# Moving input-gate groups, scan decays and two normalisations in a GRU, state-space, attention and feed-forward kernel

### What is the reference?

```python
# x: (32, 32, 256), cond: (32, 256)
def cell(h, xt):                                  # GRU, 32 steps
    i_r, i_z, i_n = split(xt @ W_ih + b_ih); h_r, h_z, h_n = split(h @ W_hh + b_hh)
    r, z = sigmoid(i_r + h_r), sigmoid(i_z + h_z)
    return (1 - z) * tanh(i_n + r * h_n) + z * h
hs = scan(cell, cond, x)                          # (32, 32, 256)
delta = softplus(hs @ W_delta @ W_dt + b_dt); Bp, Cp = hs @ W_B, hs @ W_C
h_t = exp(-delta * exp(A_log)) * h_{t-1} + delta * Bp * hs     # 16 states a channel
x = x + einsum(h, Cp) + hs * D
xn = x * rsqrt(mean(x * x) + eps) * g_norm * (1 + scale(cond)) + shift(cond)
q, k, v = split(xn @ W_qkv)                       # 16 heads of 16
q, k = rms_norm(q) * g_q, rms_norm(k) * g_k       # over each head
o = softmax(q @ k.T / 4) @ v
z = o + o @ W_out
h = layer_norm(gelu(silu(bitlinear(z, w1, b1))))  # 8-bit activations, ternary weights, 1024 wide
x = x + bitlinear(h, w2, b2)
```

### What was edited?

Five things change together. Input group 1 moves from step 0 to step 1 and group 2 from step 1 to step 4; step 5's presets are made by rows as well. On ScalarE a chunk's decays go ahead of the copy of the step bias, and the parts of the third-last chunk are spread over steps 28 and 29. q and k are computed from x times the modulation (`xm`) without 1/rms; 1/rms and the shift's contribution, now computed for 4 columns (one for each sequence), are put on by VectorE behind the product. The squares for the mean are taken in two parts. In the softmax the exponentials are transposed as they are, TensorE sums them over keys with `one_sel` beside the product with v, and VectorE divides behind both. Some `keep_clock` counts change.

```diff
-        def attended(half):
-
-            return banks[:, HEAD_BANK[half]:HEAD_BANK[half] + 4, 0:32]
+        def attended(half, c0):
+
+            return banks[:, HEAD_BANK[half]:HEAD_BANK[half] + 4, c0:c0 + 32]
 
         def ternary_weight(w):
             return (w1i[:].rearrange("p q c -> p (q c)"), w2i[:].rearrange("p q c -> p (q c)"))[w]
 
+        def shift_of(u):
+            return banks[:, 2, D + u * BL:D + (u + 1) * BL]
...
+        EARLY = CHUNKS[FOURTH][1]
-        INPUT_GATES = {0: 1, 1: 2, 5: 3}
+        INPUT_GATES = {1: 1, 4: 2, 5: 3}
...
+        MAGNITUDES_THIRD = 28
-        PARTS = {CHUNKS[k][1] + 2: k for k in range(THIRD)} | {28: THIRD, 31: SECOND}
+        PARTS = {CHUNKS[k][1] + 2: k for k in range(THIRD)} | {31: SECOND}
...
-                return s == 0 or s - 1 in ENDS or s - 1 in INPUT_GATES or s - 1 in (STEP_WEIGHT, MODULATION)
+                return s < GROUPS or s - 1 in ENDS or s == 6 or s - 1 in (STEP_WEIGHT, MODULATION)
...
-                elif u == 2:
-                    pe.wait_ge(scan_ready[SECOND], nth(SECOND, Q, Q))
                 for q in range(Q):
                     if u < 2 * Q:
-                        pe.matmul(qk_columns(u), qk_weight(q, u), shift[:, q], start=(q == 0 and u % 2 == 0), stop=False,
-                                  skip_group_check=True)
+                        pe.matmul(shift_of(u), qk_weight(q, u), all_b(shift[:, q])[:, :, 0], start=(q == 0), stop=(q == Q - 1), skip_group_check=True)
                     else:
                         pe.matmul(banks[:, V_BANK, 0:D], shift[:, q], w_qkv[:, q, 2 * D:3 * D], start=(q == 0), stop=False,
                                   skip_group_check=True)
+
+            def half_of_qk(half):
+
+                for q in range(Q):
+                    pe.wait_ge(scaled_ready, q + 1)
+                    for u in (2 * half, 2 * half + 1):
+                        mm = pe.matmul(qk_columns(u), qk_weight(q, u), xm[:, q], start=(q == 0 and u % 2 == 0), stop=(q == Q - 1), skip_group_check=True)
+                mm.then_inc(raw_psum, 1)
...
-            for u in (0, 1, 4):
+            for u in range(2 * Q + 1):
                 shift_part(u)
             pe.wait_ge(modT_ready, 1)
             pe.wait_ge(du_ready[LAST], nth(LAST, 1, 1))
-            keep_clock(SPARE_5, 3)
+            keep_clock(SPARE_5, 6)
             pe.wait_ge(fed_ready[LAST], nth(LAST, Q, Q))
             keep_clock(SPARE_5, 3)
-            for u in (2, 3):
-                shift_part(u)
...
-            pe.wait_ge(sq_ready, 1)
+            pe.wait_ge(sq_ready, 2)
...
+            for half in range(Q):
+                half_of_qk(half)
...
-            keep_clock(R_BANK, 3)
-
-            for u in range(2 * Q):
-                if u == 0:
-                    pe.wait_ge(xn_ready, 1)
-                for q in range(Q):
-                    mm = pe.matmul(qk_columns(u), qk_weight(q, u), xn[:, q], start=False, stop=(q == Q - 1),
-                                   skip_group_check=True)
-                if u % 2 == 1:
-                    mm.then_inc(raw_psum, 1)
...
+            pe.wait_ge(xn_ready, 1)
...
-            for event, count in ((sub_ready, 3), (exp_ready, 3), (den_ready, 6)):
+            for event, count in ((sub_ready, 3), (exp_ready, 2)):
                 pe.wait_ge(event, 1)
                 keep_clock(HEAD_BANK[0] + 1, count)
             pe.wait_ge(wmean_ready, 2)
 
-            p_of = pT[:].rearrange("p (h g c) -> p h g c", g=4, h=Q)
+            e_of = pT[:].rearrange("p (h g c) -> p h g c", g=4, h=Q)
+
+            def over_keys(half, c0, value):
+
+                for r in range(4):
+                    for g in range(4):
+                        for e in range(2):
+                            mm = pe.matmul(banks[32 * g:32 * g + 32, HEAD_BANK[half] + r, c0:c0 + 32], value(r, e, half * P + 32 * g),
+                                           e_of[32 * r:32 * r + 32, half, g, 32 * e:32 * e + 32], start=(e == 0), stop=(e == 1))
+                return mm
+
+            pe.wait_ge(halfm_ready, 7)
             for half in range(Q):
                 pe.wait_ge(pT_ready, half + 1)
-                for r in range(4):
-                    for g in range(4):
-                        f = half * P + 32 * g
-                        for e in range(2):
-                            mm = pe.matmul(banks[32 * g:32 * g + 32, HEAD_BANK[half] + r, 0:32], v_sel[32 * r:32 * r + 32, e, f:f + 32],
-                                           p_of[32 * r:32 * r + 32, half, g, 32 * e:32 * e + 32], start=(e == 0), stop=(e == 1))
-                mm.then_inc(pv_psum, 1)
+                over_keys(half, 32, lambda r, e, f: one_sel[32 * r:32 * r + 32, e])
+                over_keys(half, 0, lambda r, e, f: v_sel[32 * r:32 * r + 32, e, f:f + 32]).then_inc(pv_psum, 1)
...
-                pe.wait_ge((oT_ready, pT_ready)[q], (1, Q + 1)[q])
+                pe.wait_ge(oT_ready, q + 1)
...
-                keep_clock(SPARE_BANK, 4)
+                keep_clock(SPARE_BANK, 4 if event is ymx_ready else 5)
...
+            def squares(part):
+
+                act.wait_ge(x2_ready, (FOURTH + 1, len(CHUNKS))[part])
+                at = (slice(0, EARLY), slice(EARLY, T))[part]
+                act.activation(sq[:].rearrange("p q (b t) -> p q b t", b=BL)[:, :, :, at], x2T[:, :, :, at], ACT.Square).then_inc(sq_ready, 1)
...
-                if s in TAKE_STEPS:
-                    act.wait_ge(vT_ready[TAKE_STEPS[s]], nth(TAKE_STEPS[s], 1, 1))
-                    set_step_bias()
...
                     decays(DECAYS[s])
+                if s in TAKE_STEPS:
+                    act.wait_ge(vT_ready[TAKE_STEPS[s]], nth(TAKE_STEPS[s], 1, 1))
+                    set_step_bias()
...
+                if s == MAGNITUDES_THIRD:
+                    magnitudes(THIRD)
+                if s == MAGNITUDES_THIRD + 1:
+                    exponentials(THIRD)
...
-            for i in (4, 5):
-                weight_sum(i)
-
-            act.wait_ge(x2_ready, len(CHUNKS))
-            act.activation(sq[:], x2T[:].rearrange("p q b t -> p q (b t)"), ACT.Square).then_inc(sq_ready, 1)
+            weight_sum(4)
+            squares(0)
+            weight_sum(5)
+            squares(1)
...
-                act.wait_ge(raw_psum, u + 1)
-                act.activation(sq_u[:, u], banks[:, 2 + u, 0:Q * TOK].rearrange("p (q c) -> p q c", q=Q), ACT.Square).then_inc(usq_ready, 1)
+                act.wait_ge(scaled_ready, Q + 2 * u + 2)
+                act.activation(sq_u[:, u], raw[:, u], ACT.Square).then_inc(usq_ready, 1)
...
-            act.wait_ge(pv_psum, 1)
-            act.activation(oT[:, 0].rearrange("p (r c) -> p r c", r=4), attended(0), ACT.Copy).then_inc(oT_ready, 1)
...
-                dve.tensor_tensor(all_b(xn[:, q]), x2T[:, q], mod[:, q].unsqueeze(2).broadcast_to([P, BL, T]), ALU.mult).then_inc(xm_ready, 1)
+                dve.tensor_tensor(all_b(xm[:, q]), x2T[:, q], mod[:, q].unsqueeze(2).broadcast_to([P, BL, T]), ALU.mult).then_inc(scaled_ready, 1)
             dve.wait_ge(rstd_ready, 1)
-            dve.wait_ge(xm_ready, Q)
-            dve.tensor_tensor(xn[:], xn[:], rstd[:].unsqueeze(1).broadcast_to([P, Q, TOK]), ALU.mult).then_inc(xn_ready, 1)
+            for half in range(Q):
+                dve.wait_ge(raw_psum, half + 1)
+                dve.tensor_tensor(raw[:, half], banks[:, 2 + half, 0:2 * TOK].rearrange("p (u c) -> p u c", u=2),
+                                  rstd[:].unsqueeze(1).broadcast_to([P, 2, TOK]), ALU.mult).then_inc(scaled_ready, 1)
+                dve.wait_ge(scaled_ready, Q + 2 * half + 1)
+                by_token = raw[:, half].rearrange("p u (b t) -> p (u b) t", b=BL)
+                dve.tensor_tensor(by_token, by_token, banks[:, 2, D + 2 * half * BL:D + 2 * (half + 1) * BL].unsqueeze(2).broadcast_to([P, 2 * BL, T]),
+                                  ALU.add).then_inc(scaled_ready, 1)
+            dve.tensor_tensor(xn[:], xm[:], rstd[:].unsqueeze(1).broadcast_to([P, Q, TOK]), ALU.mult).then_inc(xn_ready, 1)
...
-            def sums(half):
+            def keys_first(half):
                 dve.wait_ge(exp_ready, half + 1)
-                dve.tensor_reduce(of_heads(den, half), e_heads(half), AX.X, ALU.add).then_inc(den_ready, 1)
-
-            def one_over_sums(half):
-                dve.wait_ge(den_ready, half + 1)
-                dve.reciprocal(of_heads(den, half), of_heads(den, half)).then_inc(inv_ready, 1)
-
-            def probabilities(half):
+                dve.transpose(pT[:, 256 * half:256 * (half + 1)], e_half(half)).then_inc(pT_ready, 1)
+
+            def weighted_mean(half):
+                dve.wait_ge(pv_psum, half + 1)
+                by_query = oT[:, half].rearrange("p (r c) -> p r c", r=4)
+                dve.reciprocal(inv_den[:, half], attended(half, 32)).then_inc(inv_ready, 1)
                 dve.wait_ge(inv_ready, half + 1)
```

(44 more changed lines are left out.)

### Where does the old version spend its time?

The page is one execution under the profiler, slowest core; times in us unless marked ns, Lnnn a source line. Parts: engine busy times, 40 slices in busy tenths (PEclk is TensorE's granted clock), DMA queues, the critical chain, the costliest instruction groups (busy, mean ns, idle before and its releaser), DMA issues.

```text
span 129.4 us, 6445 instructions; the slowest of 8 cores (126.0 to 129.4 us)
## 1 busy us (share of the span) xinstructions
PE 108.3 (84%) x2661; PEld 72.3 (56%) x2665; DVE 89.9 (69%) x290; ACT 67.3 (52%) x271; POOL 63.4 (49%) x124
## 2 busy tenths in 40 slices
PE   6974999898989898898889897838996979569991
PEld 6932556656766676767766665526555746313440
DVE  1033245567788788888897988989983296689981
ACT  3002126456674765666637678656804665139740
POOL 6000300005558669488799898799770208301120
PEclk9997569999999999999999999985599999955899
DMA  2895010114141232231312501116488750000001
GB/s 29 227 288 146 5 46 0 48 40 114 46 129 52 56 125 50 69 107 43 119 56 53 151 14 54 39 30 185 94 207 133 162 214 6 0 8 0 0 0 41
DMA packets 10338, 10.30 MB, mean 80 GB/s; under 512 B 2754, under 2 KB 9410, under 8 KB 10308
## 3 DMA queue, kind: packets, MB, share of 16 engines
q1 hardware_dynamic: 10308, 9.88, 28.5%
HBM read 9.68 MB, written 0.19 MB: 76 GB/s over the span
## 4 chain that ended last, share of the span: by engine, by line
DVE 38%; PE 21%; issue 10%; POOL 10%; ACT 9%; DMA 6%; SPq 2%; DVEq 1%; POOLq 0%
DMA ident<-in_ident 6%; PE banks L589 6%; DVE state L1078 5%; DVE units L1021 4%; DVE n_pre L1014 4%; DVE rn L1011 4%; ACT n_tanh L830 3%; PE banks L538 3%; DVE soft L1064 3%; PE banks L547 2%; DVE x2T L1096 2%; POOL fed L415 2%; POOL read L432 2%; POOL rate L399 2%; PE banks L663 2%
## 5 line engine op out<-in xcount | busy, mean ns | idle before, releaser
L589 PE MATMUL banks<-w_hh,units 128*4 128x64 f32 x1536 | 28.4, 222 | 6.8 <-DVE units L1028 5.7
L589 PEld LDWEIGHTS banks<-w_hh,units 128*4 128x4 f32 x1536 | 22.0, 88 | 14.6 <-DVE units L1028 12.4
L822 ACT ACTIVATE r_tanh<-banks 128x64 f32<-128x64 f32 x32 | 7.2, 224 | 27.9 <-PE banks L589 27.7
L554 PE MATMUL banks<-gi,ident 128*128 128x64 f32 (+1 forms) x108 | 19.2, 295 | 0.2 <-ACT r_tanh L822 0.2
L663 PE MATMUL banks<-w1i,ident_b 128*128 128x512 bf16 x58 | 16.9, 442 | 1.9 <-DVE h_pre L1267 0.8
L399 POOL TENSOR_TENSOR rate<-soft,a_pos 128x512 f32<-128x512 f32 (+1 forms) x7 | 9.0, 1280 | 18.2 <-DVE soft L1064 18.2
L432 POOL TENSOR_TENSOR read<-state,bc_all 128x256 f32<-128x256 f32 (+1 forms) x16 | 13.1, 822 | 8.6 <-DVE state L1078 8.6
L554 PEld LDWEIGHTS banks<-gi,ident 128*128 128x128 f32 x108 | 14.7, 189 | 4.2 <-issue 0.4
L415 POOL TENSOR_TENSOR fed<-du,bc_all 128x256 f32<-128x256 f32 (+1 forms) x16 | 12.9, 832 | 0.2 <-POOL du L408 0.2
L1011 DVE SCALAR_TENSOR_TENSOR rn<-r_tanh,banks 128x64 f32<-128x64 f32 x32 | 6.9, 216 | 8.6 <-ACT r_tanh L822 5.0
L663 PEld LDWEIGHTS banks<-w1i,ident_b 128*128 128x128 bf16 x62 | 6.5, 112 | 11.3 <-issue 4.7
(11 more groups left out here) (173 smaller groups left out, 184.6 us busy)
## 6 DMA issues: line engine op xcount, KB each, us to landing
w_raw<-in_w SPq DMA_DIRECT2D x16, 128.0 KB, 3.7
bc_all<-bc_rows SPq DMA_DIRECT2D x12, 128.0 KB
w_ih<-in_w_ih SPq DMA_DIRECT2D x1, 768.0 KB, 5.6
w_hh<-in_w_hh SPq DMA_DIRECT2D x3, 256.0 KB, 7.3
w_qkv<-in_w_qkv SPq DMA_DIRECT2D x6, 128.0 KB, 3.3
w_emb<-in_w_emb SPq DMA_DIRECT2D x4, 128.0 KB, 3.4
b_all<-in_b SPq DMA_DIRECT2D x1, 512.0 KB, 9.0
ln_g_all<-in_ln_g SPq DMA_DIRECT2D x1, 512.0 KB, 8.4
```

The costliest lines, as they stand in the source:

```text
L554: return pe.matmul(banks[:, bank, 0:c1 - c0], ident[:, t0:t0 + P], gi[:, s // GROUP, c0:c1], start=True, stop=False, skip_group_check=True)
L589: mm = pe.matmul(banks[32 * j:32 * j + BL, bank, 0:GATE], h_of(s, q), w_hh[:, gate, q, j], start=False, stop=(q == Q - 1), skip_group_chec ...
```

### What were the times without the change?

| | before |
|---|---|
| time, median of 2 runs | 130.54 us (130.19 to 130.89) |
| the profiled execution: its own time | 131.49 us |
| its span on the slowest core, core 0 | 129.4 us |
| spans of the 8 cores | 126.0 to 129.4 us |
| mean granted TensorE clock, core 0 and the other seven | 0.921; 0.972 to 0.987 |
| busy on core 0: PE, DVE, ACT, POOL | 108.3, 89.9, 67.3, 63.4 us |
| hidden products of steps 0 to 3 start at | 9.12, 14.59, 18.38, 20.95 us |
| of steps 4 to 7 | 23.10, 25.26, 27.80, 29.96 us |
| last sum of the scan ends, xn is ready, logits of half 0 are ready | 97.22, 99.55, 104.5 us |
| last softmax subtraction ends, z is complete | 106.31, 110.85 us |

### What did the forecast say?

The prediction took the kernel as a serial chain: the GRU's steps, then everything behind the scan. From 130.5 us, start -1.7, decays -1.3, q and k -0.6 and softmax +0.2 gave 127.1 us, range 125.7 to 128.8.

### Did it help?

Slower: a run takes 3.6% more time than it did.

The changed kernel takes 135.0 us (median of 11 runs, 134.11 to 135.76), the kernel before 130.62 us (10 runs, 129.15 to 131.31). The ratio is 1.036, with a 95% interval of 1.032 to 1.040: it is 4.4 us slower, where 3.5 us less were forecast.

The account below looks back on a forecast made before the run.

Parts of the forecast that it names:

- the 2.8% that were forecast for them: All parts but the softmax: start -1.7, decays -1.3, q and k -0.6 us, a gain of 3.6 us.
- Softmax, forecast +0.2: Behind the exponentials: product with v 1.45 us earlier, but twice the 128 products, reciprocals and multiplications behind: +0.2 us.
- The earlier start: Softmax: without sums, reciprocals and multiplications ahead of the transposes, the product with v can start 1.45 us earlier.
- counter-case: Shift products shrink, so TensorE's clock stays at 1.2 GHz through q, k and softmax: about 133 us; slower by over 2%: 0.02.
- Start, forecast -1.7: GRU's first steps: step 1 begins 2.6 us earlier, step 5 costs about 0.4, step 2 gives back some 0.5; net -1.7.
- step 1 would begin at once, near 11.95 us: Start: with input group 1 moved into step 1, it begins near 11.95 in place of 14.59 us, 2.6 earlier.
- The group added at step 4: GRU start: step 4 gets an input group, which costs about 0.4 us, the excess step 5 shows now (2.54 against 2.16).
- Decays, forecast -1.3: Scans in the recurrence: six chunks no longer wait for ScalarE, and the split at step 28 frees 0.2: -1.3 us.
- the wait of 0.26 us: Recurrence: the scan waits 0.26 us for ScalarE, which spent 0.23 on the bias copy; six chunks lie so on the chain.
- q and k, forecast -0.6: Behind the last scan: product starts about 1.3 us earlier, two VectorE passes of about 0.43 follow; q ready 0.6 us earlier.
- the product starts behind the mean square: q and k: the 2.05 us product no longer waits for 1/rms and xn, so starts about 1.3 us earlier.

### Why was the prediction wrong?

The kernel became 4.4 us slower because of the new softmax. With the old softmax put back and all else of the change kept, it took 129.64 us against 131.1 of the kernel before beside it (ratio 0.995); with the new softmax alone it took 134.73 (ratio 1.032). The other parts together are worth about half a per cent, not the 2.8% that were forecast for them. "Products" are matmul records of the trace, medians are over the eight cores of one profiled execution, and a step's time is taken from state to state.

1. **Softmax, forecast +0.2, measured +3.3 us** (medians, last exponential to the softmax's result oT complete, 3.53 to 6.86). The earlier start was sized rightly: the first small product comes 1.5 us sooner. What failed is the step that priced the second 128 small products as the first, 1.46 us, and the division by the multiplication's time.
   - The small products took 5.31 us instead of 1.46: 128 more (1.46), a stop of 1.83 to 2.25 us on every core, and a lower clock behind the stop. The stop is a matter of where TensorE's instruction stream is cut. At about 254 matmuls and weight loads for each packet of 16 KB, 128 products with their loads use up a packet in 1.46 us. Over eight kernels on eight cores, every stop of TensorE over 0.2 us without a releaser stands at one of a few fixed counts of instructions from the start of the kernel, some 254 or a multiple apart, except 13 in traces in which matmul records are missing. No two neighbouring ones of these borders were less than 3.16 us apart, in any trace. 256 products in a row must cross two: on core 0 the first at 105.94 us and the second at 109.42, while the queue's packet between them began at 106.79 and took 1.34 us. With the sums cut to a quarter (160 products) the stop was as long, at the same count of instructions, now ahead of the last product. With 20 unread products fewer at the very start of that kernel, and the burst untouched, it was gone from there on every core, and the ratio went from 1.023 to 1.008 (medians of all executions, 133.62 and 132.98 us; four cores stopped at the first border instead, for 0.26 to 1.61 us). With 1.68 us of unread products put between the halves, the stop shrank to 0.27 us and the kernel was no slower (134.16 us). Most borders show no such cost: of some 20 on core 0 of the changed kernel, two stop TensorE for more than 0.2 us, for 1.47 us at the start and for 1.92 us in this burst. That the stop is a wait for the packet is my reading; the traces show the times of both, not what the packet brought.
   - The two reciprocals of 128 values a partition took 0.96 us each, not the 0.3 of the multiplication beside them (0.29); that of 8 values in the old softmax took 0.20. One of them stands on the chain, and the stretch behind the last product grew from 0.33 to 1.32 us. By the two durations a further value costs about (0.96 - 0.20) / 120 = 6.3 ns, an estimate, as the long one reads PSUM and the short one SBUF; the multiplication takes at most 0.29 / 128 = 2.3 ns a value.
2. **The clock behind the softmax, not in the sum, measured +1.3 us.** From 108 to 112 us the granted clock was 0.54 in place of 1.00 (medians), from 112 to 116 it was 0.50 in place of 0.93. Of the unread products of 512 columns, one begins 0.216 us behind the other at a granted clock of 1.0 and 0.427 at 0.50 (medians of 292 and 94 pairs, changed kernel, eight cores), about 2.4 and 1.2 columns a ns; the forecast calls the two levels 2.4 and 1.2 GHz. The stretch from oT to the 8-bit input of the feed-forward part grew from 2.23 to 2.74 us, from there to the first product of that part with its bias from 1.77 to 2.30, and the rest by 0.2. The clock is low there with the new softmax alone and high with the old one put back. The forecast had named a low clock as its counter-case, with a chance of 0.02 for a slower kernel, but for another reason (the small shift products) and lasting from 88 us through q, k and the softmax. Its first half came: from 84 to 96 us the clock was 0.64 in place of 0.86. But from 96 to 104 us it was at 1.00 on every core. What in the new softmax lowers it stays open: it has 7 unread wide products fewer ahead of the small ones, and stretches in which TensorE waits; filling the stop with unread products moved the fall back by one stretch, no further.
3. **Start, forecast -1.7, measured about 0** (step 0 to step 7, 17.88 to 17.54 us by the medians of the stretch, 17.4 to 17.5 by the sum of the steps' medians). The step that failed is that step 1 would begin at once, near 11.95 us, with no transfer to wait for. The forecast read core 0, which waited for the transfer until 12.40 us and ran at a granted clock of 0.50 behind it, up to 18 us: its step 1 came 5.25 us behind step 0, the median core's 3.65. In the changed kernel step 1 came 2.87 us behind, because TensorE stopped 0.23 to 1.47 us in the presets (the products that put the input part of the gates into place), in the same place on seven cores (on core 0 ahead of the last 11 of 24 presets). In the kernel before, that count of instructions fell in the input group that waited for the transfer. Step 2 then came 2.90 us behind step 1 in place of 2.29: four cores stopped again, for 0.24 to 0.57 us, in step 2's products of the hidden state. The group added at step 4 cost 0.45 (2.61 in place of 2.16), as forecast; the presets of step 5 are not made by rows, and both kernels have 336 row products. Both stops stand at the borders of the instruction stream described above: the first at the 219th weight load, where the kernel with 20 unread products fewer stops too, on some of its cores, though another instruction stands there.
4. **Decays, forecast -1.3, measured -0.70 us** (step 7 to step 31, 52.95 to 52.25). The mechanism was right; the term was mis-sized, as the wait of 0.26 us had cost a step only 0.15 (2.31 in place of 2.16), and one of the six steps (18 to 19) kept it (2.30).
5. **q and k, forecast -0.6, measured +0.1 us** (5.85 to 5.97 from the last scan sum to q). The step "the product starts behind the mean square" held; that the mean square would begin as soon behind the scan as before did not. It began 1.24 us behind the sum instead of 0.50, because TensorE, in order, was at shift products and unread products, and at the lower clock for longer: on the two cores with a mean clock of 0.72 from 84 to 96 us it began at 0.36, on the other six (0.57 to 0.67) at 1.05 to 1.64. In the kernel with the old softmax, 3 unread products fewer brought it to 0.36 and q to 5.20 by the medians: the forecast 0.65 us. That kernel went from 0.995 to 0.987 of the kernel before, with intervals that overlap.

The parts by medians: -0.6 up to the last scan sum, +0.1, +3.3 and +1.3, in all +4.1 us of the measured 4.4. (Medians do not add: the median span went from 126.8 to 130.6 us.)

### What carries over to other kernels?

Before moving sums from VectorE to TensorE as many tiny products, count instructions and not only columns: here two borders of the instruction stream, 128 products with their weight loads apart, were never crossed in less than 3.16 us, so TensorE stood idle for the 2 us that 128 products of 11 ns between them did not fill, and the stop left its place in the burst when 20 unread products went from the start of the kernel. Divide where the values are few (8 for each partition in 0.20 us, not 128 in 0.96). Read a wait on all cores before pricing its removal, and ask what else it covered: here one stop lay under a transfer, and a few unread products had become the queue that an earlier product waited in.

### What did the runs show of the hardware that I had not expected?

- A stop of 1.8 to 2.3 us in TensorE's work, with no semaphore behind it, at a fixed count of instructions from the start of the kernel: the 2630th weight load in the changed kernel and in that with a quarter of the sums, where it met another product; with 20 unread products fewer at the far start it was gone from the burst's end.
- A product of 4 columns cost nearly what one of 128 columns did: 16 took 3.41 us (0.21 each), where 8 products of 128 columns had taken 1.91 us (0.24 each), both at a granted clock of 0.50. Narrowing the shift products saved nothing; there were twice as many ahead of the last scan.
- VectorE's reciprocal took 0.96 us where a multiplication of the same 128 values took 0.29.
